# RWKV tiles passed between engines in halves, half of the softmax scaling on ScalarE, and new orders of work

## The chip, the cores and the metric

One Trainium2 chip, all 8 cores, one program. Each core gets 2 of the 16 sequences (256 positions by 256 channels) and never talks to the others. The metric is the device time of the slowest core in microseconds (us). The profile is one profiled execution, read on its slowest core, core 2.

## What is computed

Four residual layers over x of 16 x 256 x 256, all in float32, each with a layer norm in front:

```python
x = x + attention(_layernorm(x), ...)   # 16 heads of 128, 4 key/value groups, rope, causal softmax
x = x + ffn(_layernorm(x), ...)         # (silu(x @ gate.T) * (x @ up.T)) @ down.T, 256 -> 1024 -> 256
x = x + rwkv(_layernorm(x), ...)        # below
x = x + ffn(_layernorm(x), ...)         # the same weights again
# rwkv: h = layer_norm(x); hh = h shifted by one position
#   k, v, r = mixes of h and hh, each @ its weight
#   wkv = e2 * v / (e1 * aa + e2);  x = x + sigmoid(r) * wkv @ Wo.T
#   h = layer_norm(x);  kk, rr = mixes of h and hh
#   x = x + sigmoid(rr @ Wcr.T) * (silu(kk @ Wkey.T) @ Wval.T)
```

## The kernel before

**Tiling.** A sequence is 2 row blocks of 128 positions (`NB` = 2), and 256 channels are 2 chunks of 128 (`NK` = 2). The attention runs over 8 tiles `t` (a group of 4 heads for one sequence). A tile has three parts `u`: part 0 holds the scores of the first row block (128 keys), parts 1 and 2 those of the second row block (256 keys, two heads each). The probabilities lie in `probs`.

**Three products for one.** `products` (L204) multiplies float32 matrices as sums of a rounded "hi" and a rest "lo": hi\*hi, lo\*hi, hi\*lo. So whatever TensorE (PE) reads has been rounded by ScalarE (ACT) and had its rest taken by VectorE (DVE) or GpSimd (POOL). A tile goes PE, ACT, DVE and back to PE at each step.

**What sets the order.** Each engine runs a hand-written list of stages (`TENSOR_ORDER`, `SCALAR_ORDER`, `VECTOR_ORDER`, `GPSIMD_ORDER`), named kind.index.part, strictly in that order; waits are on semaphores. A stage whose input is late holds all behind it on its engine. The stages that matter here:

- ACT: `exps.t.u` (L865, exponentials with row sums), `phi` and `ohi` (L808, rounding transposed probabilities and sums), `wghi`, `wohi`, `fwhi`, `rwhi` (rounding weights), `silu.n.d` and `hhi.n.d` of the feed-forward of sequence n.
- DVE: `maxima`, `rinv.t.b` (L1070, reciprocal of the row sums), `norm.t.b` (L1077, scales the probabilities of row block b), `plo`, `olo`, `gate`, `hlo`.
- PE: `scores.t.u`, `turnp.t.u` (transposes of the probabilities, L634), `sums`, `out`, `up`, `down`, `warm` (matmuls on a tile of nothing, L771, that only keep PE busy).
- RWKV of sequence s: `ryhat`/`yhat` (normalised rows, L1021), `rturn` (PE transposes), `rshift` (ACT, L893), `diff` (L490), `mix.s.m` (L1144), `mixhi` (ACT, L903), `mixlo` (L470), `proj.s.m` (PE), `floor`, `wexp`, `rtanh`, `gr` (L1161), `ge` (L1165), `o` (L1172), `ohat` (ACT, L920), `orest` (L475), `rout` (PE), `yadd` (L1179), `key`, `cr`, `val`. Until now each is one hand-over of 128 x 512: the consumer waits for the whole.

In row block 1 (the second), `norm.t.1` is one DVE instruction over 128 x 1024, and `turnp.t.1` and `turnp.t.2` wait for it.

Of the kernel before, what the change touches and what calls it, by code (L numbers as in the profile page):

```python
# [89 lines left out]
def stages_of(text):  # L90
# [5 lines left out]
    warm.11 turnx.0 warm.11 project.0.0 project.0.1 warm.7 turnx.1 project.0.2 project.1.0 warm.9 warm.2  # L96
    turnq.0.0 warm.2 turnq.0.1 project.1.1 project.1.2 turnq.0.2 warm.5 warm.2 scores.0.0 scores.0.1 project.2.0
    project.2.1 scores.0.2 turnp.0.0 turnq.1.0 turnq.1.1 turnq.1.2 project.2.2 sums.0.0 project.3.0 scores.1.0
    turnp.0.1 turnp.0.2 scores.1.1 project.3.1 scores.1.2 turnq.2.0 turnq.2.1 project.3.2 sums.0.1 turnq.2.2
    project.4.0 turnp.1.0 scores.2.0 scores.2.1 turnp.1.1 turnp.1.2 out.0 project.4.1 scores.2.2 turnq.3.0  # L100
    turnq.3.1 turnq.3.2 project.4.2 sums.1.0 turnp.2.0 sums.1.1 scores.3.0 turnp.2.1 scores.3.1 project.5.0
    turnp.2.2 turnq.4.0 out.1 scores.3.2 turnq.4.1 sums.2.0 project.5.1 project.5.2 turnq.4.2 sums.2.1
    scores.4.0 scores.4.1 turnp.3.0 project.6.0 turnp.3.1 turnp.3.2 sums.3.0 out.2 scores.4.2 project.6.1
    turnq.5.0 project.6.2 turnq.5.1 turnq.5.2 sums.3.1 turnp.4.0 scores.5.0 turnp.4.1 turnp.4.2 project.7.0
    sums.4.0 out.3 scores.5.1 project.7.1 scores.5.2 sums.4.1 turnq.6.0 project.7.2 turnq.6.1 turnp.5.0
    turnq.6.2 out.4 turnp.5.1 turnp.5.2 sums.5.0 scores.6.0 scores.6.1 sums.5.1 turnq.7.0 scores.6.2 turnq.7.1
    turnq.7.2 out.5 turnp.6.0 turnp.6.1 scores.7.0 turnp.6.2 scores.7.1 fturn.0 sums.6.0 sums.6.1 up.0.0
    scores.7.2 up.0.1 out.6 turnp.7.0 turnp.7.1 turnp.7.2 up.0.2 up.0.3 down.0.0 sums.7.0 down.0.1 sums.7.1
    up.0.4 down.0.2 out.7 up.0.5 up.0.6 down.0.3 down.0.4 fturn.1 up.0.7 down.0.5 up.1.0 up.1.1 down.0.6
    down.0.7 up.1.2 down.1.0 up.1.3 down.1.1 up.1.4 rturn.0.0 down.1.2 up.1.5 down.1.3 up.1.6 down.1.4 up.1.7  # L110
    down.1.5 proj.0.0 down.1.6 down.1.7 proj.0.1 proj.0.2 rturn.1.0 warm.4.1 warm.8.1 rout.0 proj.1.0 warm.4.1
    rturn.0.1 proj.1.1 proj.1.2 key.0.0 key.0.1 key.0.2 rout.1 key.0.3 cr.0 val.0.0 rturn.1.1 val.0.1 val.0.2
    val.0.3 key.1.0 key.1.1 key.1.2 cr.1 fturn.2 key.1.3 val.1.0 up.2.0 up.2.1 up.2.2 val.1.1 up.2.3 down.2.0
    down.2.1 up.2.4 val.1.2 val.1.3 down.2.2 up.2.5 down.2.3 up.2.6 down.2.4 fturn.3 up.2.7 down.2.5 down.2.6
    up.3.0 up.3.1 up.3.2 down.2.7 up.3.3 down.3.0 down.3.1 up.3.4 down.3.2 up.3.5 up.3.6 down.3.3 up.3.7
# [8 lines left out]
    qhi.2.1 normalise.3.1 square.3.2 exps.1.1 vhi.3 qhi.2.2 ohi.0.1 exps.1.2 phi.1.0 normalise.3.2 square.4.0
    exps.2.0 phi.1.1 wghi.3.0 phi.1.2 normalise.4.0 square.4.1 exps.2.1 qhi.3.0 exps.2.2 qhi.3.1 qhi.3.2
    wghi.3.1 ohi.1.0 normalise.4.1 square.4.2 phi.2.0 ohi.1.1 vhi.4 square.5.0 phi.2.1 exps.3.0 phi.2.2 exps.3.1
    normalise.4.2 qhi.4.0 normalise.5.0 exps.3.2 ohi.2.0 qhi.4.1 square.5.1 qhi.4.2 wohi.2 square.5.2 ohi.2.1
    vhi.5 normalise.5.1 phi.3.0 normalise.5.2 square.6.0 phi.3.1 phi.3.2 exps.4.0 ohi.3.0 normalise.6.0
# [1148 lines left out]
```

## Time and profile before

| | |
|---|---|
| three timed runs | 278.01, 278.87, 306.63 us; median 278.87 |
| the profiled execution | 278.27 us, span of its slowest core 276.5 us |
| spans of the 8 cores | 273.8 to 276.5 us |
| granted TensorE clock, mean per core | 0.986 to 1.000 |

The span runs from the first to the last instruction of a core, so 1.8 us of the execution's time lie around it. Busy shares in the rows below are averages of a stretch; who is waited for is read from the chain and from single instructions.

### The profile page before, as it was taken

The page shows a single profiled execution, that of the slowest core. Times are in us where ns is not written, and L with a number is a line of the kernel's source. Part 1 is how long each engine was busy: PE and PEld are TensorE (multiplying, and loading weights), DVE is VectorE, ACT ScalarE, POOL GpSimd, SP SyncE. Part 2 cuts the span into 40 slices and gives each one's busy share as a digit, 9 for nine tenths or more (in the row PEclk, how much of TensorE's full clock was granted, in tenths as well). Part 3 has the DMA queues.
Part 4 walks back from the last instruction along what each step waited for, and adds up shares of the span by engine and source line. Part 5 has one row for each costly group of instructions (what it writes and reads, how often), then busy time and mean ns, then how long its engine had stood idle before and what let it go on. Part 6 is the DMA issues. An engine that isn't in the chain of part 4 may idle for free.

```text
span 276.5 us, 5495 instructions; the slowest of 8 cores (273.8 to 276.5 us)
## 1 busy us (share of the span) xinstructions
...
## 2 busy tenths in 40 slices
...
DMA packets 5290, 13.85 MB, mean 50 GB/s; under 512 B 656, under 2 KB 1936, under 8 KB 5264
## 3 DMA queue, kind: packets, MB, share of 16 engines
...
## 4 chain that ended last, share of the span: by engine, by line
PE 75%; DVE 10%; ACT 7%; issue 3%; DMA 2%; POOL 1%; SPq 0%; ACTq 0%
PE bank L204 63%; PE bank L607 5%; PE bank L634 4%; ACT sq L819 2%; DMA wg_raw<-w_group 2%; ACT qn L840 2%; DVE csum L991 1%; PE bank L565 1%; ACT probs L865 1%; DVE wg_lo L448 1%; DVE probs L1077 1%; PE bank L620 1%; PE bank L771 1%; ACT qT_hi L808 1%; DVE wg_raw L996 1%
## 5 line engine op out<-in xcount | busy, mean ns | idle before, releaser
L204 PE MATMUL bank<-xT_hi,fw_hi 128*128 128x256 f32 x128 | 36.2, 283 | 0.0
L204 PE MATMUL bank<-xT_lo,fw_hi 128*128 128x256 f32 x128 | 35.9, 280 | 0.0
L204 PE MATMUL bank<-xT_hi,fw_lo 128*128 128x256 f32 x128 | 35.9, 280 | 0.0
L865 ACT ACTIVATE probs<-bank,negmax 128x128 f32<-128x128 f32 (+1 forms) x64 | 28.4, 508 | 4.5 <-DVE negmax L1064 4.4
L879 ACT ACTIVATE f_h<-bank 128x256 f32<-128x256 f32 x32 | 12.2, 383 | 26.7 <-PE bank L204 24.3
L958 POOL TENSOR_TENSOR rstd<-ve,half 128x4 f32<-128x4 f32 (+1 forms) x24 | 28.0, 1169 | 1.9
L819 ACT ACTIVATE sq<-bank 128x128 bf16<-128x128 f32 x80 | 23.1, 362 | 7.2 <-PE bank L204 7.2
L1111 DVE TENSOR_TENSOR f_h<-f_h,bank 128x256 f32<-128x256 f32 x32 | 13.3, 417 | 18.4 <-ACT f_h L879 18.4
L204 PE MATMUL bank<-wg_hi,xT_hi 128*128 128x512 f32 (+1 forms) x64 | 23.4, 366 | 3.2 <-DVE xT_lo L1036 2.5
L840 ACT ACTIVATE qn<-bank,rstd 128x128 f32<-128x128 f32 x80 | 25.1, 448 | 0.5 <-DVE v_lo L1044 0.5
L204 PEld LDWEIGHTS bank<-xT_hi,fw_hi 128*128 128x128 f32 x128 | 24.1, 188 | 0.1
L204 PEld LDWEIGHTS bank<-xT_lo,fw_hi 128*128 128x128 f32 x128 | 24.1, 188 | 0.1
L204 PEld LDWEIGHTS bank<-xT_hi,fw_lo 128*128 128x128 f32 x128 | 24.1, 188 | 0.0
L485 POOL TENSOR_TENSOR f_h_lo<-f_h,f_h_hi 128x256 fp32r<-128x256 f32 x10 | 8.9, 891 | 35.0 <-ACT f_h_hi L884 35.0
L204 PE MATMUL bank<-wg_lo,xT_hi 128*128 128x512 f32 (+1 forms) x64 | 22.1, 346 | 0.0
L204 PE MATMUL bank<-wg_hi,xT_lo 128*128 128x512 f32 (+1 forms) x64 | 22.1, 345 | 0.0
L884 ACT CAST f_h_hi<-f_h 128x256 fp32r<-128x256 f32 x32 | 12.9, 405 | 12.7 <-PE bank L204 8.3
L819 ACT ACTIVATION_READ_ACCUMULATOR sq<-bank 128x1 f32 x80 | 20.4, 294 | 0.0
L771 PE MATMUL bank<-idle 128*128 128x512 bf16 x65 | 19.1, 448 | 1.3 <-POOL deps L975 1.3
L204 PE MATMUL bank<-qT_hi 128*128 128x128 f32 (+1 forms) x64 | 20.2, 316 | 0.0
L1036 DVE TENSOR_TENSOR pT_lo<-bank,pT_hi 128x512 fp32r<-128x512 f32 x24 | 16.2, 683 | 4.5 <-ACT pT_hi L808 4.5
L204 PE MATMUL bank<-fw_hi,f_h_hi 128*128 128x256 f32 x64 | 18.3, 286 | 0.3 <-DVE f_h_lo L485 0.3
...
## 6 DMA issues: line engine op xcount, KB each, us to landing
...
```

Source lines behind the costliest of these rows:

```text
L204: mm = pe.matmul(out, lhs[a], rhs[b], start=first and n == 0, stop=last and n == 2, skip_group_check=True)
L607: return pe.matmul(o, src, ident[:, :], start=clear, stop=False, is_transpose=True, skip_group_check=True)
L634: mm = pe.transpose(bank[:, h * P:(h + 1) * P], src, ident[:, :])
L771: pe.matmul(G[0][:, :] if tail else W[:, :], idle[:, 0:P], idle[:, :], start=True, stop=True, skip_group_check=True)
L819: a = act.activation(sq[:, u, h * D:(h + 1) * D], bank[:, at:at + D], ACT.Square, accum_out=ssum[:, u, h:h + 1])
L840: a = act.activation(qn[:, u, h * D:(h + 1) * D], bank[:, at:at + D], ACT.Copy, scale=rstd[:, u, h:h + 1])
L865: a = act.activation(probs[:, u, h * keys:(h + 1) * keys], bank[:, h * keys:(h + 1) * keys], ACT.Exp, bias=negmax[:, r:r + 1], accum_out=r ...
L879: act.activation(f_h[:, t % 2, :], G[t % 2][:, 0:SEQ], ACT.Silu).then_inc(silu, 1)
L884: act.copy(f_hs[0][:, d % 2, :], f_h[:, d % 2, :]).then_inc(h_hi, 1)
L958: pool.tensor_tensor(rstd[:, u, 0:n], ve[:, u, 0:n], half[:, 0:n], ALU.pow).then_inc(rstd_ready, 1)
L1036: dve.tensor_tensor(lo, turn_bank(use)[:, 0:width], hi.bitcast(F32), ALU.subtract).then_inc(turned_lo[use[0]], 1)
L1111: dve.tensor_tensor(h, h, G[t % 2][:, SEQ:2 * SEQ], ALU.mult).then_inc(h_made, 1)
```

## The change

1. **Scaling of the second row block.** `norm.t.1` leaves DVE. A new ACT stage `even.t` scales `probs` head by head, four ACTIVATEs of 128 x 256 with the reciprocal as scale. `norm.t.0` stays on DVE.
2. **Halves.** In the RWKV layer (`rshift`, `diff`, `mix`, `mixhi`, `mixlo`, `rtanh`, `gr`, `ge`, `o`, `ohat`, `orest`) each stage signals per 256 columns, and `project_mix`, `by_rows` and `key` run the chunk k outermost, waiting for one chunk at a time. The layer norms' `apply` signals per row block, and `turn` waits per row block. The number of matmuls of a product is unchanged.
3. **New orders** on all four engines. Warm-up matmuls go from 65 to 63, placed anew. `norm` falls from 16 to 8 stages on DVE, which takes over 3 `wglo`, 3 `first`, 2 `rotate` and 5 `hlo` from POOL.

```diff
-                    dve.tensor_tensor(pr, pr, by, ALU.mult).then_inc(p_ready, 1)
+                    dve.tensor_tensor(pr, pr, by, ALU.mult).then_inc(p_ready[b], 1)
...
+                def even(t, _):
+
+                    act.wait_ge(r_ready, NB * t + 2)
+                    for h in range(REP):
+                        pr = probs[:, 1 + h // 2, (h % 2) * SEQ:(h % 2 + 1) * SEQ]
+                        a = act.activation(pr, pr, ACT.Copy, scale=rinv[:, REP + h:REP + h + 1])
+                    a.then_inc(p_ready[1], 1)
...
         def o_rest(eng, s, _):
-            eng.wait_ge(rs[s]["o_hi"], 1)
-            eng.tensor_tensor(mixs[s][2][1][:, :, :], mixf[s][:, SLOT_O, :, :], mixs[s][2][0][:, :, :].bitcast(F32),
-                              ALU.subtract).then_inc(split("orest", s)[0], 1)
+            for k in range(NK):
+                eng.wait_ge(rs[s]["o_hi"], k + 1)
+                eng.tensor_tensor(mixs[s][2][1][:, k, :], mixf[s][:, SLOT_O, k, :], mixs[s][2][0][:, k, :].bitcast(F32),
+                                  ALU.subtract).then_inc(split("orest", s)[0], 1)
...
-                def by_rows(o, lhs, rhs):
-                    for b in range(NB):
-                        for k in range(NK):
+                def by_rows(o, lhs, rhs, *ready):
+                    for k in range(NK):
+                        pe.wait_ge(*part_of(*ready, k))
+                        for b in range(NB):
...
-    rwhi.0 fxhi.0 ohi.6.0 exps.7.0 ohi.6.1 exps.7.1 exps.7.2 silu.0.0 silu.0.1 hhi.0.0 rwhi.1 phi.7.0 phi.7.1
...
+    turnp.6.0 turnp.6.1 scores.7.0 turnp.6.2 sums.6.0 scores.7.1 fturn.0 sums.6.1 up.0.0 up.0.1 scores.7.2
+    turnp.7.0 up.0.2 out.6 turnp.7.1 down.0.0 turnp.7.2 down.0.1 up.0.3 sums.7.0 sums.7.1 up.0.4 down.0.2 out.7
...
+    silu.0.0 exps.7.1 silu.0.1 exps.7.2 hhi.0.0 even.7.0 phi.7.0 hhi.0.1 silu.0.2 phi.7.1 hhi.0.2 phi.7.2 rwhi.2
```

**Place 1: ScalarE, from the end of the attention into the first feed-forward.** `probs,rowsum` are the `exps` of tile 7, `f_h` the `silu`, `pT_hi` the `phi`. Before:

```order
L865 ACTIVATE probs,rowsum<-bank6,negmax 128x128 x4
L808 CAST oT_hi<-bank2 128x512
L865 ACTIVATE probs,rowsum<-bank5,negmax 128x256 x2
L865 ACTIVATE probs,rowsum<-bank6,negmax 128x256 x2
L879 ACT_TABLE_LOAD
L879 ACTIVATE f_h<-bank0 128x256
L879 ACTIVATE f_h<-bank1 128x256
L884 CAST f_h_hi<-f_h 128x256
L803 CAST rw_hi<-rw_raw 128x1024
L808 CAST pT_hi<-bank3 128x512
```

After (the line before these is the other `oT_hi` of tile 6):

```order
L897 ACT_TABLE_LOAD
L897 ACTIVATE f_h<-bank0 128x256
L883 ACT_TABLE_LOAD
L883 ACTIVATE probs,rowsum<-bank5,negmax 128x256 x2
L897 ACT_TABLE_LOAD
L897 ACTIVATE f_h<-bank1 128x256
L883 ACT_TABLE_LOAD
L883 ACTIVATE probs,rowsum<-bank6,negmax 128x256 x2
L902 CAST f_h_hi<-f_h 128x256
L872 ACTIVATE probs<-probs,rinv 128x256 x4
L818 CAST pT_hi<-bank3 128x512
L902 CAST f_h_hi<-f_h 128x256
```

Two `silu` have moved in among the `exps`; another table load follows right behind the last row shown, so there are five where there was one.

**Place 2: VectorE in the RWKV layer, from the first layer's statistics of sequence 1 to the rest of o of sequence 0.** `ri0` and `mixf0` are sequence 0, `yh1` is the normalised input (and later the difference) of sequence 1. Before:

```order
L1161 SCALAR_TENSOR_TENSOR ri0<-th0,ri0 128x512
L1021 TENSOR_SCALAR yh1<-x,r_mv1,r_rstd1 128x256 x2
L1165 TENSOR_TENSOR ri0<-ri0,e20 128x512
L1172 TENSOR_TENSOR mixf0<-bank7,ri0 128x512
L490 TENSOR_TENSOR yh1<-hT1 128x512
L475 TENSOR_TENSOR mix02_lo<-mixf0,mix02_hi 128x512
L1144 SCALAR_TENSOR_TENSOR mixf1<-yh1,cols,hT1 128x256 x4
L1179 SCALAR_TENSOR_TENSOR y0<-bank2,y0 128x512
```

After:

```order
L1186 SCALAR_TENSOR_TENSOR ri0<-th0,ri0 128x256 x2
L1192 TENSOR_TENSOR ri0<-ri0,e20 128x256 x2
L1043 TENSOR_SCALAR yh1<-x,r_mv1,r_rstd1 128x256 x2
L1200 TENSOR_TENSOR mixf0<-bank7,ri0 128x256 x2
L484 TENSOR_TENSOR mix02_lo<-mixf0,mix02_hi 128x256 x2
L500 TENSOR_TENSOR yh1<-hT1 128x256 x2
L1168 SCALAR_TENSOR_TENSOR mixf1<-yh1,cols,hT1 128x256 x2
L1207 SCALAR_TENSOR_TENSOR y0<-bank2,y0 128x512
```

The chain of o of sequence 0 now stands ahead of sequence 1's difference, the second product with `e20` ahead of `yh1`, and one `mix` instead of two ahead of `y0`. On ScalarE the `ohat` (`mix02_hi`) has moved ahead of `rshift.1.0` in the same way.

**Place 3: ScalarE in the start-up, from the second `xhi` on.** `wo_hi`, `fw_hi`, `wg_hi` round weights, `sq` and `qn` belong to the query/key norms. Before:

```order
L795 CAST wo_hi<-wo_raw 128x1024
L819 ACTIVATE sq,ssum<-bank0 128x128 x2
L791 CAST wg_hi<-wg_raw 128x768
L828 CAST v_hi<-bank0 128x256
L819 ACTIVATE sq,ssum<-bank1 128x128 x4
L799 CAST fw_hi<-fw_raw 128x1024 x2
L840 ACTIVATE qn<-bank0,rstd 128x128 x2
L840 ACTIVATE qn<-bank1,rstd 128x128 x4
L799 CAST fw_hi<-fw_raw 128x1024
L808 CAST qT_hi<-bank4 128x512
L819 ACTIVATE sq,ssum<-bank0 128x128 x4
L808 CAST qT_hi<-bank2 128x512
```

After:

```order
L829 ACTIVATE sq,ssum<-bank0 128x128 x2
L809 CAST fw_hi<-fw_raw 128x1024
L838 CAST v_hi<-bank0 128x256
L829 ACTIVATE sq,ssum<-bank1 128x128 x4
L850 ACTIVATE qn<-bank0,rstd 128x128 x2
L801 CAST wg_hi<-wg_raw 128x768
L809 CAST fw_hi<-fw_raw 128x1024
L818 CAST qT_hi<-bank4 128x512
L850 ACTIVATE qn<-bank1,rstd 128x128 x4
L829 ACTIVATE sq,ssum<-bank0 128x128 x4
L818 CAST qT_hi<-bank2 128x512
L801 CAST wg_hi<-wg_raw 128x768
```

Ahead of `qhi.0.2` (the `qT_hi` of 128x256 that comes soon after both pieces) stand one `wohi`, one `fwhi` and `square.1.2` fewer, and one `wghi` more.

## Rows read from the trace of the kernel before

**Rows 1.** Busy time by stretch; columns stand in the first line, x counts instructions.

```profile
core 2: us, PE busy (x) PEld busy (x) DVE busy (x) ACT busy (x) POOL busy (x), PEclk, DMA share, GB/s
30.00:45.00 15.00, 14.52 (x101) 12.01 (x99) 14.53 (x25) 15.00 (x66) 9.95 (x12) 1.00 0.16 53
45.00:65.00 20.00, 18.93 (x132) 16.51 (x130) 18.92 (x32) 19.33 (x83) 17.55 (x17) 1.00 0.01 2
65.00:190.00 125.00, 124.95 (x965) 117.76 (x966) 108.44 (x210) 91.77 (x313) 58.69 (x54) 1.00 0.12 37
190.00:206.40 16.40, 12.77 (x89) 9.76 (x88) 14.24 (x39) 7.87 (x14) 5.33 (x5) 1.00 0.00 1
206.40:271.00 64.60, 64.58 (x540) 64.25 (x540) 35.76 (x86) 29.33 (x63) 11.47 (x13) 1.00 0.02 5
```

**Rows 2.** Chain that ended last, from 196 us on: start, us, what.

```profile
196.12 0.66 PE bank L565 x4
196.78 2.59 PE bank L771 x12
...
200.97 0.69 DVE y L1179
...
206.38 3.10 PE bank L204 x24
...
251.93 18.55 PE bank L204 x156
```

**Rows 3.** Timeline of VectorE in the RWKV layer: start, us, instruction.

```profile
187.76 0.42 DVE L485 TENSOR_TENSOR f_h_lo<-f_h,f_h_hi 128x256 fp32r<-128x256 f32 x1
...
195.33 0.73 DVE L1021 TENSOR_SCALAR yh<-x,r_mv,r_rstd 128x256 f32<-128x256 f32 x2 [0.59 <-POOL r_rstd L967]
...
198.54 0.69 DVE L475 TENSOR_TENSOR mix_lo<-mixf,mix_hi 128x512 fp32r<-128x512 f32 x1
```

**Rows 4.** Timeline of ScalarE around the RWKV layer.

```profile
172.03 0.71 ACT L884 CAST f_h_hi<-f_h 128x256 fp32r<-128x256 f32 x2
...
196.88 1.02 ACT L893 ACTIVATE hT<-bank,cols 128x256 f32<-128x256 f32 x2 [2.94 <-PE bank L565]
197.79 0.61 ACT L920 CAST mix_hi<-mixf 128x512 fp32r<-128x512 f32 x1
```

**Rows 5.** Timeline of ScalarE, 53 to 62 us.

```profile
53.14 1.12 ACT L791 CAST wg_hi<-wg_raw 128x768 fp32r<-128x768 f32 x1
53.87 0.58 ACT L819 ACTIVATE sq<-bank 128x128 bf16<-128x128 f32 x1
...
61.83 0.85 ACT L808 CAST pT_hi<-bank 128x512 fp32r<-128x512 f32 x1
```

**Rows 6.** Timeline of VectorE: the scaling of tile 1 and of tile 7.

```profile
62.64 2.35 DVE L1077 TENSOR_TENSOR probs<-probs,rinv 128x1024 f32<-128x1024 f32 x1
...
150.08 1.23 DVE L1077 TENSOR_TENSOR probs<-probs,rinv 128x1024 f32<-128x1024 f32 x1
```

**Rows 7.** Timeline of ScalarE, 142 to 152 us.

```profile
142.53 1.05 ACT L803 CAST rw_hi<-rw_raw 128x1024 fp32r<-128x1024 f32 x1
143.48 0.59 ACT L873 CAST xT_hi<-bank 128x512 fp32r<-128x512 f32 x1
...
144.68 0.38 ACT L865 ACTIVATE probs<-bank,negmax 128x128 f32<-128x128 f32 x1
...
146.06 0.61 ACT L808 CAST oT_hi<-bank 128x512 fp32r<-128x512 f32 x1
...
148.81 0.48 ACT L865 ACTIVATE probs<-bank,negmax 128x256 f32<-128x256 f32 x1 [1.23 <-DVE negmax L1064]
...
149.85 1.28 ACT L879 ACT_TABLE_LOAD   x1
151.15 0.66 ACT L879 ACTIVATE f_h<-bank 128x256 f32<-128x256 f32 x2
```

**Rows 8.** Timeline of TensorE: transposes of tiles 6 and 7.

```profile
141.34 0.62 PE L634 MATMUL bank<-ident,probs 128*128 128x128 f32 x4
...
151.91 1.47 PE L634 MATMUL bank<-ident,probs 128*128 128x128 f32 x12
```

More of the change, by code:

```diff
@@ L95 @@
 TENSOR_ORDER = stages_of("""
[L96 to L115, printed above, removed]
@@ L116 @@
-    down.3.4 down.3.5 down.3.6 down.3.7
+    warm.11 warm.5 turnx.0 warm.11 project.0.0 project.0.1 warm.7 turnx.1 project.0.2 project.1.0 warm.9
+    turnq.0.0 project.1.1 turnq.0.1 turnq.0.2 project.1.2 scores.0.0 scores.0.1 project.2.0 project.2.1
+    scores.0.2 turnp.0.0 turnq.1.0 warm.2 turnq.1.1 project.2.2 turnq.1.2 sums.0.0 warm.2 project.3.0 scores.1.0
+    turnp.0.1 turnp.0.2 scores.1.1 project.3.1 scores.1.2 turnq.2.0 turnq.2.1 sums.0.1 turnq.2.2 project.3.2
+    project.4.0 turnp.1.0 scores.2.0 out.0 turnp.1.1 turnp.1.2 scores.2.1 project.4.1 turnq.3.0 scores.2.2
@@ new lines @@
+    turnp.5.1 turnp.5.2 scores.6.0 scores.6.1 sums.5.0 sums.5.1 scores.6.2 turnq.7.0 turnq.7.1 turnq.7.2 out.5
+    turnp.6.0 turnp.6.1 scores.7.0 turnp.6.2 sums.6.0 scores.7.1 fturn.0 sums.6.1 up.0.0 up.0.1 scores.7.2
+    turnp.7.0 up.0.2 out.6 turnp.7.1 down.0.0 turnp.7.2 down.0.1 up.0.3 sums.7.0 sums.7.1 up.0.4 down.0.2 out.7
+    up.0.5 up.0.6 down.0.3 down.0.4 fturn.1 up.0.7 down.0.5 up.1.0 down.0.6 up.1.1 down.0.7 up.1.2 down.1.0
+    up.1.3 down.1.1 rturn.0.0 up.1.4 up.1.5 down.1.2 down.1.3 up.1.6 down.1.4 up.1.7 down.1.5 proj.0.0 down.1.6
```

266 lines of the change are left out of this document (146 added, 120 removed).

## Prediction, made before the changed kernel ran

> **What bounds the kernel now.** I read the busy time by stretch first, then the chain that ended last, then the timelines of single engines. In the stretches the reader is to see two long ones that TensorE fills: 124.95 of 125 us from 65 to 190, and 64.58 of 64.60 from 206.4 to 271 [rows 1]. An engine made faster there gives nothing; a stage that comes late there costs its full delay. What can be won lies in two places.
>
> The first is the start-up. ScalarE is busy 15.00 of 15 us and then 19.33 of 20, VectorE 14.53 and 18.92 [rows 1]. TensorE is fed by these two, and it reaches the transposes of tile 1's second row block (`turnp.1.1`) when VectorE's scaling, 2.35 us from 62.64, has ended at about 65.0 [rows 6].
>
> The second is the RWKV layer between 190 and 206.4, where TensorE is busy 12.77 of 16.40 us [rows 1]. The chain shows that even this is flattering, since 2.59 us of it are 12 warm-up matmuls [rows 2].
>
> **The halves.** Take o of sequence 0. Before, VectorE's `yh` of sequence 1 (two instructions, 0.73 us from 195.33) is followed by `ge` and `o`, ScalarE rounds o only at 197.79, after `hT` which took 1.02 us, and the rest is taken at 198.54 and ends at 199.23 [rows 3, 4]. `rout` starts on it. After, `ge` stands ahead of `yh`, so `o` can start when `yh` ends, at 196.06. An instruction of 128x256 took 0.42 us on VectorE against 0.69 for 128x512, and a pair of roundings took 0.71 us on ScalarE [rows 3, 4]. So the first half is multiplied by 196.5, rounded by 196.9 and its rest taken by 197.3, the second half about 0.35 us behind: `rout` starts 1.9 us earlier. The price of halving is small: two times 0.42 less about 0.08 of overlap, for 0.69, is 0.1 us a stage.
>
> Not all of the 1.9 us reach the end. `yadd` now waits for VectorE's own queue (difference and first mix of sequence 1, both behind the rest of o), until about 199.45 where it stood at 200.97 [rows 2]: 1.5 us earlier. Behind its statistics stand two more mixes, each 0.8 us, so `yhat` moves by about 0.9. Then the halves help again. `proj.1.1` started at 206.38, waiting for a rest [rows 2], and can now start on a half at about 204.3. But `key.0.0` hangs on the chain of sequence 0's second norm (transposes, `hT`, difference, mix, rounding, rest), behind the two long exponentials, and comes about 1.5 us earlier; and `rout.1` needs `o` of sequence 1 behind another mix and a rounding, and comes some 1.2 us earlier. I take 1.3 us for the whole layer. The bounds are 0.3 us (only `proj.1.2` still gained, and the two `klo` that move to POOL in reversed order hold up `val.0.0`, for which I find 0.5 us of slack) and 2.0 us (the shift of `proj.1.1` kept whole).
>
> **The scaling on ScalarE, in the start-up.** The trace has no ACTIVATE from `probs` to `probs` at 128x256 with a scale per row. The nearest are the roundings of that size, 0.71 us for two, and `hT`, which also has a scale and a bias, 1.02 us for two [rows 4]. Four of them are 1.4 to 2.0 us; I take 1.5, since no bias is read and both ends are in SBUF as with the roundings. Off VectorE go 1.23 us a tile in most tiles and 2.35 in tile 1 [rows 6].
>
> What decides is what ScalarE must do before `turnp.1.1`. Comparing the orders, the stages up to and with `even.1` are those that before stood up to and with `exps.1.2`, plus `even.0`, one rounding of weights (`wghi.3.0`) and `even.1` itself. Before, that list ended when the next rounding started, at 61.83, and a rounding of 128x768 holds the engine from 53.14 to 53.87, 0.73 us [rows 5]. Since ScalarE is full, the new list ends at 61.83 + 1.5 + 0.73 + 1.5 = 65.6, where VectorE's scaling ended at 65.0: `turnp.1.1` is 0.6 us later. In return TensorE has by then done `out.0` instead of `scores.2.1`. A matmul of 256 columns takes 18.55 / 156 = 0.119 us [rows 2], so `out.0`, 24 matmuls, takes 2.8 us, and `scores.2.1` with six and its mask about 0.85. TensorE is ahead by 1.95 - 0.6 = 1.3 us when it becomes the bound. The bounds: 0.3 us at 2.0 us per `even`, and 1.9 if ScalarE's moved weight roundings also close small gaps.
>
> In the full stretch `even` lies beside TensorE's work: ScalarE was busy 91.77 of 125 us [rows 1], and six more `even` make it 101. I cost it at nothing there; if that cover were gone each tile would cost up to its 1.5 us.
>
> **The orders, where the attention ends.** Here I see a loss. Before, ScalarE ran all `exps` of tile 7 and then the first `silu`, with one table load of 1.28 us [rows 7]. Now `silu.0.0` and `silu.0.1` stand between the `exps`, and five loads stand where one stood; four of them are ahead of `even.7`, for which `turnp.7.1` waits. ScalarE's way from the end of `phi.6.2`, at 142.53: `exps.7.0` 1.38 (144.68 to 146.06), a wait for and the rounding of the transposed input 0.5, weights 0.95 (142.53 to 143.48), two roundings of 128x512 together 1.0, four loads at 1.30 from start to start 5.2, two `silu` 0.66, two `exps` of two heads at 1.0 each (148.81 to 149.85) 2.0, one rounding 0.3, `even.7` 1.5; together 13.5, so 156.0 [rows 7]. TensorE's way from `turnp.6.2`, which starts at 141.34 [rows 8], to `turnp.7.1` by the new order: two `turnp` and `fturn` 1.35, `sums` 0.7 and 1.4, three `up` 4.2, two `scores` 1.7, `out.6` 2.8; together 12.15, so 153.5, and 0.3 more since `turnp.7.0` waits for VectorE behind the first `silu`. It then stands for 156.0 - 153.8 = 2.2 us. Before, all twelve transposes ran from 151.91 without a wait. Every stage behind is full, so the 2.2 us go to the end. Bounds: 0, if ScalarE finds `exps.7.0` and the weights done earlier than this, and 2.7 with `even` at 2.0.
>
> The same row shows how a load ends: it starts at 149.85, and the next ACTIVATE starts at 151.15, 0.02 us behind its end [rows 7]. The Trainium skill ("ScalarE: Activation LUTs", What ACT_TABLE_LOAD costs) gives each switch a drain of about 1.38 us beside a load of 1.28, 2.66 us in all. By that page four switches would hold `even.7` 5.5 us longer, and the sum below would be 283.4 us instead; I go by the row.
>
> **The sum.** 276.5 us of span, less 1.3 in the start-up, plus 2.2 at the end of the attention, less 1.3 in RWKV, is 276.1. The profiled execution took 1.8 us more than its span, which gives 277.9 us. It took 278.27 itself, and the median of the runs shown is 278.87: a forecast of no change that a measurement of this kernel could tell, which I put at about 2% (5.6 us) either way.
>
> **The rivals.**
>
> *The loads are hidden.* `even.7` comes in time and TensorE never waits: 277.9 - 2.2 = 275.7 us. For it: some of ScalarE's work ahead of the loads waits only for TensorE, and TensorE may itself arrive later. Against: 5.2 us of loads stand beside a way of TensorE that leaves ScalarE only 12 us for 8.3 of other work.
>
> *The scaling becomes the bound (slower).* `norm.t.1` ran on VectorE straight behind the reciprocal; `even.t` stands in a strict queue behind roundings and norms of other tiles. If it comes 1 us late in each of the six tiles of the full stretch, the time is 277.9 + 6 = 283.9 us, and already with 0.2 us a tile it passes the kernel before. It decides from the point where ScalarE runs behind scores by more than TensorE's stages between `scores.t.2` and `turnp.t.1`. For it: ScalarE at 101 of 125 us. Against: by the new order 5.4 to 11 us of TensorE's stages lie between these two in tiles 2 to 6.
>
> *The halves give nothing*, because VectorE, at 14.24 of 16.40 us in that stretch [rows 1], pays 0.1 us for some 25 halved stages and loses what the hand-overs win: 277.9 + 1.3 = 279.2 us.
>
> *Each switch drains*, the page's rule as a mechanism here: the first ACTIVATE behind a load starts later by as much again as the load, 4 x 1.28 = 5.1 us more for `even.7`, 283.0 us. Against it is the gap of 0.02 us.
>
> **How the numbers follow.** Forecast 0.45; loads hidden 0.22; scaling late 0.14; halves nothing 0.12; drain 0.03; the remaining 0.04 is for stalls that I have not found. The likeliest is 277.9. The range goes down to 274.4, where the loads are hidden and both gains stand at their upper bounds (276.5 - 1.9 - 2.0 + 1.8), and up to 281.0, which takes in the halves giving nothing and the scaling late by half a microsecond a tile. Over 2% faster (below 273.3) needs more than all bounds together: 0.05. Over 2% slower (above 284.4) needs the scaling late by more than 1 us a tile, or the drain with something else: 0.05. The same: 0.90.
>
> **What would show it.** The start-up step is right if `turnp.1.1` starts near 65.6 with `out.0` done. The load step is right if TensorE stands about 2 us before the second transposes of tile 7, put down to ScalarE's `probs`, and wrong if the table loads end before TensorE arrives. `even` is sized right if its four ACTIVATEs take 1.5 us. The halves are right if `rout.0` starts nearly 2 us nearer to `yh` of sequence 1, and if TensorE's idle and warm-up time in that layer falls by some 1.3 us. The whole is wrong if TensorE shows waits for `probs` in tiles 2 to 6.

## The result, and the profile after

| | before | after |
|---|---|---|
| median of 20 runs each | 277.95 us | 279.19 us |
| profiled execution: span of the slowest core | 276.5 us (core 2) | 277.5 us (core 4) |
| spans of the 8 cores | 273.8 to 276.5 us | 274.7 to 277.5 us |

The ratio is 1.0046, with a 95% interval from 1.0036 to 1.0055: slower by 1.3 us, where the forecast of 277.9 stood a third of a per cent under its kernel before. The time lies in the range, but on the other side of no change. In some executions, before and after alike, the cores of a die show a mean granted clock of 0.81 to 0.90 and the time is 4% or more longer; the ratios leave these out, and `e13_rwhi`, with only two others (279.51 and 281.66 us), has none. The page of the kernel after, its spans and busy times:

```profile
span 277.5 us, 5559 instructions; the slowest of 8 cores (274.7 to 277.5 us)
PE 258.8 (93%) x1916; PEld 235.5 (85%) x1919; DVE 210.0 (76%) x463; ACT 199.7 (72%) x643; POOL 97.4 (35%) x112
```

The stretches that answer to [rows 1], on core 4 after (start:end, length, busy time of PE, PEld, DVE, ACT and POOL with counts, then the granted clock and the DMA's share and rate):

```profile
65.00:140.00 75.00, 74.97 (x566) 69.74 (x564) 65.09 (x119) 71.55 (x275) 44.49 (x46) 1.00 0.09 26
140.00:165.00 25.00, 22.47 (x158) 20.78 (x157) 16.19 (x29) 23.41 (x47) 2.07 (x2) 0.93 0.34 107
165.00:190.00 25.00, 25.00 (x214) 25.00 (x213) 18.89 (x54) 12.28 (x31) 7.64 (x7) 1.00 0.01 2
190.00:206.00 16.00, 14.88 (x111) 12.70 (x110) 13.99 (x46) 8.71 (x20) 6.40 (x8) 1.00 0.01 2
```

TensorE is as full as before from 65 to 140, though ScalarE beside it is busy 71.55 of 75 us. The hole is in the second row: 2.5 us without work, and a clock of 0.93. ScalarE on the same core, at the place of [rows 7]:

```profile
145.39 1.28 ACT L897 ACT_TABLE_LOAD   x1
146.68 0.38 ACT L897 ACTIVATE f_h<-bank 128x256 f32<-128x256 f32 x1
147.09 1.28 ACT L883 ACT_TABLE_LOAD   x1
148.38 0.47 ACT L883 ACTIVATE probs<-bank,negmax 128x256 f32<-128x256 f32 x1
...
149.42 1.28 ACT L897 ACT_TABLE_LOAD   x1
...
151.12 1.28 ACT L883 ACT_TABLE_LOAD   x1
...
153.32 0.40 ACT L902 CAST f_h_hi<-f_h 128x256 fp32r<-128x256 f32 x1
153.68 1.71 ACT L872 ACTIVATE probs<-probs,rinv 128x256 f32<-128x256 f32 x4
```

Four loads of 1.28 us stand ahead of the four ACTIVATEs of `even.7` (L872), as the order said. TensorE at `turnp.7.1`, first on core 3, then on core 4, answers to [rows 8]:

```profile
154.00 0.66 PE L645 MATMUL bank<-ident,probs 128*128 128x128 f32 x4 [2.38 <-ACT probs L872]
...
154.62 0.28 PE L205 MATMUL bank<-fw_lo,f_h_hi 128*128 128x256 f32 x1
```

```profile
155.44 1.12 PE L645 MATMUL bank<-ident,probs 128*128 128x128 f32 x4 [2.39 <-ACT probs L872]
...
156.56 0.41 PE L205 MATMUL bank<-fw_lo,f_h_hi 128*128 128x256 f32 x1
```

Both wait the same 2.4 us. But on core 4 the same transposes then take 1.12 us instead of 0.66, and a product 0.41 instead of 0.28. Windows of 2 us on core 4 show the granted clock beside it (ahead of the last two columns):

```profile
152.00:154.00 2.00, 1.04 (x9) 0.84 (x8) 0.54 (x3) 1.99 (x7) 0.00 (x0) 1.00 0.00 0
154.00:156.00 2.00, 0.56 (x3) 0.57 (x4) 2.00 (x3) 2.00 (x6) 0.00 (x0) 0.84 0.00 0
156.00:158.00 2.00, 2.00 (x11) 2.00 (x10) 1.60 (x4) 1.97 (x4) 0.00 (x0) 0.50 0.00 0
158.00:160.00 2.00, 2.00 (x16) 2.00 (x15) 1.93 (x4) 1.96 (x4) 0.00 (x0) 0.80 0.00 0
```

After the stall the clock falls to 0.50, its lower level of 1.2 GHz, and is back at 1.00 from 160 on. It does so on cores 1, 4 and 7; on the other five it stays at 1.00. These three end at 277.2, 277.5 and 277.1 us; of the others only core 2, which was late from the start, is as slow (277.3), and the rest are at 275.0 or less.

TensorE's work falls into three stretches between landmarks that every run here has: the start of `project.0.2` (the first product of 256 columns), of `turnp.6.0`, of `fturn.1`, and the end of the span. Medians over the cores, with the cores that stand apart:

| kernel | `project.0.2` to `turnp.6.0` | `turnp.6.0` to `fturn.1` | `fturn.1` to the end | ratio to before [95%] |
|---|---|---|---|---|
| before | 116.6 (115.4 to 116.6) | 29.8 | 107.7 | 1 |
| after | 115.1 | 33.0; three cores 34.2 to 34.5 | 105.4 | 1.0046 [1.0036, 1.0055] |
| e3_fill | 115.2 | 33.0 to 33.4 | 105.4 | 1.0004 [0.9988, 1.0021] |
| e1_one_load | 115.4 | 32.1 | 105.5 | 0.9978 [0.9963, 0.9993] |
| e2_tile7_dve | 115.2 | 34.0 to 34.8 | 105.5 | 1.0110 [1.0081, 1.0139] |
| e7_tiles01_dve | 116.3 | 33.0; five cores 34.3 | 105.5 | 1.0132 [1.0110, 1.0155] |
| e4_halves | 116.3 | 29.8 | 107.0; three cores 108.4 to 108.8 | 1.0024 [1.0004, 1.0043] |
| e14_halves_warm | 115.9 | 29.8 | 107.0 | 0.9979 [0.9967, 0.9992] |
| e10_orders | 116.6 | 29.8 | 108.6 | 1.0041 [1.0027, 1.0054] |
| e6_old_head | 116.1 | 29.8 | 106.3 | 0.9951 [0.9932, 0.9970] |
| b1_grouped | 115.2 | 31.1 | 105.5 | 0.9937 [0.9915, 0.9960] |
| b3_grouped | 115.2 | 30.1 | 105.5 | 0.9907 [0.9885, 0.9929] |
| b4_grouped_start | 118.7 | 30.1 | 105.5 | 1.0007 [0.9982, 1.0033] |

The change wins 1.5 us in the start-up and 2.3 behind `fturn.1`, and loses 3.2 us at the end of the attention, or 4.5 where the clock falls. The first stretch holds seven warm-up matmuls fewer than before, five of which now stand ahead of `project.0.2`; the median start of that stage over the cores is 21.3 to 21.9 us in the runs with the old order there and 21.4 to 22.1 with the new, so they do not delay it visibly.

The start-up's 1.5 us does not all arrive. `project.0.2` itself starts anywhere from 20.3 to 24.1 us, depending on the core and the execution. In the kernel before, a core that was late there made up some of it (core 2, the slowest: 23.11 us, then 115.86). Of the 13 cores that started behind 22.0 us in the five runs with that order, 11 took 115.9 us or less; with the new order the stretch is 115.0 to 115.3 on all cores but one of the changed kernel, late or not. Why the old order absorbs a late start was not settled. Between the late cores that end last the gain is 0.8 us.

### The profile page after: what moved, and what is told of

It reads as the page before. It is cut to its first block, busy times and chain, and to the rows that moved or that the text cites. A ratio compares the mean times of both kernels' runs of the same rounds, so it can differ in the third digit from the quotient of the medians.

```text
span 277.5 us, 5559 instructions; the slowest of 8 cores (274.7 to 277.5 us)
## 1 busy us (share of the span) xinstructions
PE 258.8 (93%) x1916; PEld 235.5 (85%) x1919; DVE 210.0 (76%) x463; ACT 199.7 (72%) x643; POOL 97.4 (35%) x112
## 4 chain that ended last, share of the span: by engine, by line
PE 70%; ACT 12%; DVE 7%; DMA 4%; issue 3%; POOL 2%; SPq 0%; ACTq 0%; DVEq 0%; POOLq 0%
PE bank L205 60%; PE bank L618 5%; PE bank L645 3%; ACT probs L883 2%; DMA wg_raw<-w_group 2%; DMA rw_raw<-w_rwkv 2%; ACT sq L829 2%; DVE mixf L1168 1%; PE bank L631 1%; ACT L883 1%; ACT L897 1%; ACT qn L850 1%; PE bank L576 1%; ACT wo_hi L805 1%; ACT fw_hi L809 1%
## 5 line engine op out<-in xcount | busy, mean ns | idle before, releaser
L883 ACT ACTIVATE probs<-bank,negmax 128x128 f32<-128x128 f32 (+1 forms) x64 | 29.7, 567 | 0.1
L850 ACT ACTIVATE qn<-bank,rstd 128x128 f32<-128x128 f32 x80 | 27.1, 525 | 0.5 <-POOL rstd L980 0.5
L829 ACT ACTIVATE sq<-bank 128x128 bf16<-128x128 f32 x80 | 25.1, 463 | 1.6 <-PE bank L205 1.6
L980 POOL TENSOR_TENSOR rstd<-ve,half 128x4 f32<-128x4 f32 (+1 forms) x24 | 24.9, 1037 | 1.9
L205 PEld LDWEIGHTS bank<-xT_hi,fw_hi 128*128 128x128 f32 x128 | 24.1, 189 | 0.1
L205 PEld LDWEIGHTS bank<-xT_lo,fw_hi 128*128 128x128 f32 x128 | 24.1, 188 | 0.1
L205 PEld LDWEIGHTS bank<-xT_hi,fw_lo 128*128 128x128 f32 x128 | 24.1, 189 | 0.0
L829 ACT ACTIVATION_READ_ACCUMULATOR sq<-bank 128x1 f32 x80 | 22.7, 395 | 0.0
L205 PE MATMUL bank<-wg_hi,xT_lo 128*128 128x512 f32 (+1 forms) x64 | 22.1, 345 | 0.0
L205 PE MATMUL bank<-wg_lo,xT_hi 128*128 128x512 f32 (+1 forms) x64 | 22.1, 345 | 0.0
L883 ACT ACTIVATION_READ_ACCUMULATOR probs<-bank,negmax 128x1 f32 x64 | 19.8, 352 | 0.0
L978 POOL TENSOR_TENSOR ve<-ssum,deps 128x4 f32<-128x4 f32 (+1 forms) x24 | 7.6, 316 | 34.1 <-ACT sq L829 34.0
L205 PE MATMUL bank<-fw_hi,f_h_hi 128*128 128x256 f32 x64 | 18.9, 296 | 0.3 <-DVE f_h_lo L494 0.3
```

Source lines behind the costliest of these rows:

```text
L205: mm = pe.matmul(out, lhs[a], rhs[b], start=first and n == 0, stop=last and n == 2, skip_group_check=True)
L829: a = act.activation(sq[:, u, h * D:(h + 1) * D], bank[:, at:at + D], ACT.Square, accum_out=ssum[:, u, h:h + 1])
L850: a = act.activation(qn[:, u, h * D:(h + 1) * D], bank[:, at:at + D], ACT.Copy, scale=rstd[:, u, h:h + 1])
L883: a = act.activation(probs[:, u, h * keys:(h + 1) * keys], bank[:, h * keys:(h + 1) * keys], ACT.Exp, bias=negmax[:, r:r + 1], accum_out=r ...
L978: pool.tensor_tensor(ve[:, u, 0:n], ssum[:, u, 0:n], deps[:, 0:n], ALU.add).then_inc(var_ready, 1)
L980: pool.tensor_tensor(rstd[:, u, 0:n], ve[:, u, 0:n], half[:, 0:n], ALU.pow).then_inc(rstd_ready, 1)
```

## The experiments

### The clock behind the stall

`e3_fill` keeps the stall and gives TensorE something to do in it:

```diff
+                def fill(count, _):
+                    pe.wait_ge(s_exp, U * NT - 1)
+                    for _ in range(count):
+                        pe.matmul(ACC[:, :], idle[:, 0:P], idle[:, :], start=True, stop=True, skip_group_check=True)
...
-    turnp.7.0 up.0.2 out.6 turnp.7.1
+    turnp.7.0 up.0.2 out.6 fill.10 turnp.7.1
```

> The changed kernel plus ten matmuls on an idle tile, into a bank that nobody reads, between out.6 and turnp.7.1: TensorE works through its stall instead of standing. Theory A (cores 1, 4 and 7 lost 1.2 us behind the stall because their granted clock fell in it): even.7 comes as late as before, turnp.7.1 starts at the same distance from turnp.6.0, but the granted clock is 1.00 on all cores from 154 to 165, turnp.7.1 to fturn.1 is 15.3 us on all of them, and the slowest core ends about 1.2 us earlier: ratio to the kernel before 0.999 to 1.002. Theory B (the lower clock on those cores has another cause than the stall): it still falls to about 0.5 on some, and the ratio stays 1.0046.

TensorE on core 1, which had lost its clock in the profiled execution of the changed kernel:

```profile
152.32 2.33 PE L788 MATMUL bank<-idle 128*128 128x512 bf16 x10
154.86 0.66 PE L646 MATMUL bank<-ident,probs 128*128 128x128 f32 x4 [0.21 <-ACT probs L879]
```

`turnp.7.1` starts no earlier, yet its transposes take 0.66 us, the granted clock is 1.00 on all eight cores from 140 to 165, and no core takes more than 33.4 us to `fturn.1`. The ratio fell by 0.42%, 1.2 us, and the two intervals do not touch. Theory A holds: the stall's second price is the clock, and ten matmuls that compute nothing remove it.

### The table loads, or the scaling

`e1_one_load` takes the two `silu` from between the `exps`, so that one load stands where five stood, and moves forward what feeds them:

```diff
-    silu.0.0 exps.7.1 silu.0.1 exps.7.2 hhi.0.0 even.7.0 phi.7.0
+    exps.7.1 exps.7.2 even.7.0 silu.0.0 silu.0.1 hhi.0.0 phi.7.0
...
-    maxima.7.1 rinv.7.0 fxlo.0 olo.6.0 olo.6.1 gate.0.0 norm.7.0 maxima.7.2 rwlo.1 rinv.7.1 gate.0.1
+    maxima.7.1 maxima.7.2 rinv.7.0 fxlo.0 olo.6.0 olo.6.1 norm.7.0 rinv.7.1 rwlo.1 gate.0.0 gate.0.1
...
-    scores.7.1 fturn.0 sums.6.1 up.0.0 up.0.1 scores.7.2
-    turnp.7.0 up.0.2 out.6 turnp.7.1 down.0.0 turnp.7.2
+    scores.7.1 scores.7.2 fturn.0 sums.6.1 up.0.0 up.0.1
+    turnp.7.0 out.6 turnp.7.1 turnp.7.2 up.0.2 down.0.0
```

> The changed kernel with one place re-ordered: in tile 7 ScalarE does all three exps, then even.7, then the two silu (one table load where five stand), with the scores, maxima and reciprocal of tile 7 moved forward to feed them and up.0.2, down.0.0 behind the transposes. Theory A (the four extra table loads hold even.7, TensorE stands 2.4 us and its granted clock falls in it): no wait for probs above 0.5 us at turnp.7.1, granted clock at 1.00 from 140 to 165 on all cores, turnp.6.0 to fturn.1 30 to 31 us where it was 33.0 to 34.3; ratio to the kernel before 0.991 to 0.995. Theory B (the loads only fill time in which ScalarE waits, the queue ahead of even.7 or even.7 itself sets the stall): the wait at turnp.7.1 stays above 1.5 us and the ratio is 1.002 to 1.005.

The wait at `turnp.7.1` is gone on all cores and no clock falls. What left ScalarE's way to `even.7` is four loads, 5.1 us, and with them two `silu` and a rounding, about 1 us; the run does not part the two. The loads are by far the larger share, and they made the stall. Theory A's other numbers were missed, the way to `fturn.1` by 1 us (32.1 where 30 to 31 was expected) and the ratio by 0.3%, since two other waits had stood behind it. TensorE on core 7:

```profile
152.02 1.03 PE L645 MATMUL bank<-ident,probs 128*128 128x128 f32 x8
...
156.51 0.39 PE L205 MATMUL bank<-fw_hi,f_h_hi 128*128 128x256 f32 x1 [1.05 <-DVE f_h_lo L494]
```

Its waits over the whole span (us in total, times, the longest):

```profile
PE bank L205 <- DVE f_h_lo L494: 1.3, 2, 1.1
...
PE bank L631 <- ACT probs L883: 0.6, 1, 0.6
```

On VectorE `hlo.0.1`, for which TensorE waited 1.1 us, stood behind two rests of weights of 1.22 us each.

`e2_tile7_dve` asks the reverse, with the loads kept and the scaling of tile 7 given back to VectorE:

```diff
-    silu.0.1 exps.7.2 hhi.0.0 even.7.0 phi.7.0
+    silu.0.1 exps.7.2 hhi.0.0 phi.7.0
...
-    rinv.7.1 gate.0.1
+    rinv.7.1 norm.7.1 gate.0.1
```

> The changed kernel with the scaling of row block 2 of tile 7 back on VectorE (norm.7.1 for even.7), the table loads left where they are. It splits the stall of 2.4 us before turnp.7.1. Theory A (the loads ahead of exps.7.2 make it, even.7 adds little): VectorE's scaling takes 0.7 to 1.2 us where the four ACTIVATEs took 1.71 and the rounding hhi.0.0 (0.4 us) is no longer ahead of it, so 1.2 to 1.7 us of wait stay, put down to VectorE's probs; ratio to the kernel before 1.001 to 1.003. Theory B (it is the move of the scaling to ScalarE that makes the stall): the wait falls under 0.5 us, ratio 0.997 or less.

```profile
153.04 1.23 DVE L1101 TENSOR_TENSOR probs<-probs,rinv 128x1024 f32<-128x1024 f32 x1
154.19 0.42 DVE L1135 TENSOR_TENSOR f_h<-f_h,bank 128x256 f32<-128x256 f32 x1
```

The stall fell only from 2.4 to 1.9 us, more than the 1.2 to 1.7 that theory A expected to stay. So the loads and what stands between them carry it, as theory A said, and `even.7` adds half a microsecond. The ratio was missed by far (1.0110 where 1.001 to 1.003 was expected). `gate.0.1` now stands behind those 1.23 us, `hlo` comes late by another wait of 1.1 us on four of the cores, and on the four others the granted clock is 0.81 to 0.88 from 156 to 165. That is 1.0 us more to `fturn.1` where the clock held. It is not all of the ratio, which rests on three executions: the slowest core of the profiled one also took 116.9 us ahead of `turnp.6.0`, and why is open. A mend that moves 1.2 us onto an engine whose next instruction is awaited costs what it saves.

`e13_rwhi` moves one rounding of weights, which waited 0.53 us for its DMA, behind `exps.7.0`:

```diff
-    phi.6.0 phi.6.1 rwhi.0 phi.6.2 exps.7.0 fxhi.0
+    phi.6.0 phi.6.1 phi.6.2 exps.7.0 rwhi.0 fxhi.0
```

> The changed kernel with one move: ScalarE's rounding rwhi.0, which waited 0.53 us for its DMA ahead of phi.6.2, goes behind exps.7.0. Theory A (that wait is part of the 0.8 us by which turnp.6.0 to turnp.7.1 grew beside the stall): the way from turnp.6.0 to fturn.1 on cores with an undisturbed clock falls from 33.0 to about 32.5 us and the ratio to the kernel before from 1.0046 to 1.001 to 1.004. Theory B (ScalarE's four loads decide alone; the wait is absorbed by the stall): even.7 ends at the same distance from turnp.6.0, 33.0 us stay.

On cores 4 to 7 `turnp.6.0` to `fturn.1` took 33.8 us, 0.8 more, with the same 2.4 us of stall; on cores 2 and 3, whose clock fell behind it, 35.1. (Cores 0 and 1, at a mean clock of 0.89, are not read.) Both theories miss: behind `exps.7.0` the rounding of 1.07 us stands ahead of `fxhi.0`, which rounds the input of `up.0.0`. The DMA wait was not worth its removal there.

### The RWKV layer: halves and order

`e4_halves` is the changed kernel's code with all orders of the kernel before; `e10_orders` the reverse, the code before with its own orders up to `fturn.1` and the changed kernel's behind; `e6_old_head` has both behind `fturn.1`. At the place where the two orders are joined, the last two have a wait of 0.64 us for `f_h_lo` that neither parent has.

> The halves alone: the code of the changed kernel with all four orders of the kernel before, so without the scaling on ScalarE. Theory A (the halves themselves shorten the RWKV layer, as predicted by 1.3 us): fturn.1 to the end 106.0 to 107.0 us where it was 107.7, ratio 0.994 to 0.998. Theory B (the halves pay only with the new order, in which ge stands ahead of yh; by themselves they cost 0.1 us a stage in VectorE's queue): fturn.1 to the end 107.5 to 108.5, ratio 0.999 to 1.003.

> The kernel before, in its own code without halves, with its own orders up to fturn.1 and the orders of the changed kernel behind it: the tail's order without the halves. Its twin with halves took 105.7 us from fturn.1 to the end less its own splice stall of 0.64, the halves with the old order took 106.9 to 107.0 on undisturbed cores, the kernel before 107.7 to 107.8. Theory A (order and halves need each other; ge ahead of yh pays only where o goes over in halves): 107.3 to 108.3 us from fturn.1 to the end, ratio 0.999 to 1.002. Theory B (they add: halves 0.8, order 1.2): 106.5 to 107.2, of which 0.64 is the splice stall, ratio 0.996 to 0.998.

> The orders of the kernel before up to the fourth down of the second half of FFN block 0 (up.0.6, fturn.1 and all ahead of them, with VectorE scaling row block 2), then the orders and the halves of the changed kernel to the end. Theory A (three independent pieces: start-up -0.5 or less, end of attention +3 to +4.5, RWKV -2.3 us): turnp.6.0 to fturn.1 29.8 us, fturn.1 to the end 105.4, ratio 0.990 to 0.993. Theory B (the RWKV gain is slack that the later arrival gave to VectorE and ScalarE, so it goes when the attention ends in time): fturn.1 to the end 107 or more, ratio 0.997 to 1.001.

Halves alone win 0.8 us (107.0 on the five cores whose clock held), the order alone nothing (108.6 - 0.64 = 108.0, where the kernel before takes 107.7), both together 2.0 to 2.3 (106.3 - 0.64 = 105.7, and 105.4 in the changed kernel). Order and halves need each other. `e6_old_head` also beats both kernels, as theory A said, but by 0.5%, not 0.7 to 1.0.

In `e4_halves` cores 1, 2 and 6 give back more than the halves win. TensorE on core 6, and windows there:

```profile
203.92 0.41 PE L576 MATMUL bank<-ident,yh 128*128 128x128 f32 x2 [1.31 <-DVE yh L1043]
204.56 0.44 PE L576 MATMUL bank<-ident,yh 128*128 128x128 f32 x2 [0.23 <-DVE yh L1043]
205.77 0.55 PE L205 MATMUL bank<-mix_hi,rw_hi 128*128 128x256 f32 x1 [0.77 <-DVE mix_lo L478]
```

```profile
204.00:206.00 2.00, 1.00 (x5) 0.56 (x6) 2.00 (x6) 0.96 (x3) 1.06 (x2) 0.86 0.00 0
206.00:208.00 2.00, 2.00 (x10) 2.00 (x11) 2.00 (x7) 1.88 (x5) 0.00 (x0) 0.50 0.00 0
```

The products came sooner, the warm-up matmuls between them stayed four, and TensorE stood longer at `rturn.0.1`. `e14_halves_warm` makes them nine:

```diff
-    proj.0.2 rturn.1.0 warm.4.1 warm.8.1 rout.0 proj.1.0 warm.4.1
+    proj.0.2 rturn.1.0 warm.4.1 warm.8.1 rout.0 proj.1.0 warm.9.1
```

> e4_halves (halves with the orders of the kernel before) with nine idle matmuls instead of four ahead of rturn.0.1: 1.07 us more of TensorE's wait for yh is worked through, nothing else is moved. In e4_halves TensorE stood 1.31, 0.23 and 0.77 us around rturn.0.1 and on cores 1, 2 and 6 its granted clock fell to 0.50 behind it. Theory A (that fall takes back what the halves win, 0.8 us on undisturbed cores): the clock stays at 1.00 from 200 to 212 on all cores, fturn.1 to the end is 106.9 to 107.2 us on all of them (108.4 to 108.8 on three before), ratio to the kernel before 0.995 to 0.999. Theory B (the clock falls for another reason, or the halves alone win nothing): some cores keep 108.4 or more, ratio 1.001 to 1.003.

The same two windows on core 6 of it:

```profile
204.00:206.00 2.00, 0.92 (x5) 0.40 (x4) 2.00 (x6) 0.57 (x2) 1.44 (x3) 1.00 0.00 0
206.00:208.00 2.00, 1.85 (x16) 1.88 (x17) 2.00 (x7) 2.00 (x5) 0.00 (x0) 1.00 0.00 0
```

Five idle matmuls turn a kernel that is slower than before (1.0024) into one that is faster (0.9979). All cores take 106.9 to 107.4 us, and the granted clock is 1.00 on all of them from 200 to 212.

### The start-up

`e7_tiles01_dve` gives the scaling of tiles 0 and 1 back to VectorE:

```diff
-    even.0.0 ohi.0.0
+    ohi.0.0
...
-    fwhi.4 even.1.0
+    fwhi.4
...
-    rinv.0.1 qlo.1.1
+    rinv.0.1 norm.0.1 qlo.1.1
...
-    rinv.1.1 rotate.3.1
+    rinv.1.1 norm.1.1 rotate.3.1
```

> The changed kernel with the scaling of row block 2 of tiles 0 and 1 back on VectorE, everything else left: what the scaling on ScalarE is worth in the start-up. Theory A (it took VectorE's 2.35 us off the way to turnp.1.1): VectorE's scaling comes late again, TensorE waits for probs about 1 to 2 us before turnp.1.1, and from project.0.2 to turnp.6.0 it takes 116 to 117 us where the changed kernel took 115.1; ratio 1.006 to 1.011. Theory B (the gain of 1.5 us there is that of the order alone: out.0 in front and fewer warm-ups): project.0.2 to turnp.6.0 stays at 115.1 and the ratio at 1.004 to 1.005.

```profile
47.66 0.39 PE L631 MATMUL bank<-low 128*128 128x512 bf16 x1 [0.99 <-DVE qT_lo L1058]
```

116.3 us, as theory A wanted, but by another wait. TensorE waits 1.0 us for `qT_lo` of tile 1 at 48 to 51 us (the line is core 3), as VectorE does `norm.0.1` first; at `turnp.1.1` there is no wait. So the scaling costs 1.2 us on VectorE where it stands straight behind its reciprocal. The kernel before had `norm.0.1` behind both `qlo` of tile 1, a place that was not tried with the new orders, so how the start-up's gain divides between the scaling and the order stays open. The ratio is worse than the 1.2 us make it. In the profiled execution five cores had their clock below 1.00 behind the stall where it was three, and core 0 started `project.0.2` at 23.90; whether that is all of the rest was not settled.

### Towards a version that beats both

`b1_grouped` is `e1_one_load` with its two leftover waits mended, `b3_grouped` moves one rounding more. The diff is that of `b3_grouped` against `e1_one_load`; in `b1_grouped`, `rwhi.0` stands between `phi.6.2` and `exps.7.0`. On VectorE `fwlo.5` goes behind `plo.7.2` and `rwlo.0` behind `gate.0.6`; the diff leaves these two lines out.

```diff
-    turnp.6.2 sums.6.0 scores.7.1 scores.7.2 fturn.0 sums.6.1
+    turnp.6.2 sums.6.0 scores.7.1 fturn.0 scores.7.2 sums.6.1
...
-    up.0.2 down.0.0 down.0.1 up.0.3
+    up.0.2 down.0.0 up.0.3 down.0.1
...
-    gate.0.1 hlo.0.0 fwlo.5 rwlo.0 hlo.0.1 plo.7.0
+    gate.0.1 hlo.0.0 hlo.0.1 plo.7.0
...
-    phi.6.0 phi.6.1 rwhi.0 phi.6.2 exps.7.0 fxhi.0
+    phi.6.0 phi.6.1 phi.6.2 exps.7.0 rwhi.0 fxhi.0
```

> The changed kernel with tile 7's ScalarE work grouped as in e1_one_load, and what that run left mended: rwhi.0 behind phi.6.2, scores.7.2 behind fturn.0 (its wait of 0.45 us for the exponentials), fwlo.5 and rwlo.0 behind hlo.0.1 on VectorE and down.0.1 behind up.0.3 (its wait of 1.05 us for f_h_lo). If these waits stood on TensorE's way, turnp.6.0 to fturn.1 takes 30.2 to 30.8 us where it took 32.1, and the ratio to the kernel before is 0.991 to 0.994; if they only move on to the next hand-over, it stays above 31.5 and at 0.996 or more.

> b1_grouped with rwhi.0 behind exps.7.0 on ScalarE instead of between phi.6.2 and exps.7.0. b1_grouped left one wait of TensorE at the end of the attention, 0.96 us at scores.7.2 for the bank that exps.7.0 reads, and the rounding of 1.05 us stands just ahead of exps.7.0. If that rounding is the wait, it is gone, turnp.6.0 to fturn.1 takes 30.1 to 30.3 us (31.1 before the move), and the ratio to the kernel before is 0.989 to 0.992. If the bank is late for another reason, 31.1 stays and 0.9937.

`b1_grouped` ended between its two cases: the wait for `f_h_lo` was gone, and a wait of 0.96 us for the bank of `exps.7.0` had taken its place. With `rwhi.0` behind `exps.7.0` that went too. `b3_grouped` takes 30.1 us to `fturn.1` on all cores, 0.3 more than the kernel before, keeps both gains of the change, and has a ratio of 0.9907: the fastest here, by 2.6 us over the kernel before. The move that cost `e13_rwhi` 0.8 us wins 1.0 here, where `scores.7.2` stands behind `fturn.0` and waits for that bank.

`b4_grouped_start` then tried TensorE's waits for `m` in the start-up, where it stands 0.57 and 0.49 us for the tables' products:

```diff
-    turnp.0.0 turnq.1.0 warm.2 turnq.1.1 project.2.2 turnq.1.2 sums.0.0 warm.2
+    turnp.0.0 project.2.2 turnq.1.0 turnq.1.1 turnq.1.2 sums.0.0
```

> b3_grouped with one more move on TensorE in the start-up: project.2.2 directly behind turnp.0.0 and the two warm.2 around turnq.1.0 to sums.0.0 left out (four idle matmuls). The changed kernel waits there 0.57 and 0.49 us for the tables' products m, though TensorE is ahead of the kernel before by 2 us at that point. Theory A (those waits and warm-ups are on the path, as TensorE is never idle again from there to the attention's end): project.0.2 to turnp.6.0 falls from 115.1 to 114.0 to 114.5 us, ratio 0.985 to 0.989. Theory B (ScalarE, which is full there, sets the pace): 115.1 stays, and new waits for qT_lo or probs appear before turnp.1.1.

```profile
41.68 0.58 PE L205 MATMUL bank<-wg_hi,xT_hi 128*128 128x256 f32 x1 [2.73 <-ACT qn L850]
```

```profile
40.00:42.00 2.00, 0.32 (x1) 0.32 (x2) 2.00 (x4) 2.00 (x10) 1.35 (x2) 0.74 0.00 0
42.00:44.00 2.00, 2.00 (x11) 2.00 (x11) 1.06 (x3) 0.54 (x3) 1.09 (x2) 0.50 0.00 0
44.00:46.00 2.00, 2.00 (x11) 2.00 (x11) 0.00 (x0) 0.00 (x0) 0.00 (x0) 0.50 0.00 0
```

Neither theory: theory A's gain is missing, and 118.7 us is more than the 115.1 of theory B, by another wait than B named. `project.2.2` writes a bank that ScalarE has still to read, and TensorE stands 2.73 us where it had stood 0.57 and 0.49. On core 3 the granted clock is 0.50 behind it while VectorE and ScalarE run dry, as they wait for TensorE's slowed products, and on seven of eight cores it is below 1.00 from 40 to 60. Core 1, whose clock held, took 117.0 us to `turnp.6.0`: 1.8 us is the price without the clock, and the others took 118.2 to 119.2. The whole gain of `b3_grouped` is gone.

## Why the prediction was wrong

**Start-up, -1.3.** Nearly right: 1.5 us between the landmarks on five of the cores, inside the bounds of 0.3 and 1.9, and `out.0` stood where it was said. Before, TensorE stood 0.97 us for the scaling at `turnp.1.1` on six of the eight cores; after, on none. On core 2, first before, then after:

```profile
65.05 1.09 PE L634 MATMUL bank<-ident,probs 128*128 128x128 f32 x8 [0.97 <-DVE probs L1077]
```

```profile
67.14 1.03 PE L645 MATMUL bank<-ident,probs 128*128 128x128 f32 x8
```

Counted from the start of `project.0.2`, `turnp.1.1` came at 43.4 us, where the forecast of 65.6 means 42.5. TensorE's own work in front bounds it, though narrowly: on core 3 `even.1` ended at 64.50 and `turnp.1.1` started at 64.64. The four ACTIVATEs of `even.1` took 2.26 us there, above the bound of 2.0. What the step missed is that the kernel before lets a late core catch up and the changed one does not: between the slowest cores it is 0.8.

**The scaling in the full stretch, 0.** Right: TensorE has no wait for `probs` in tiles 2 to 6, though ScalarE was busy 95% from 65 to 140. The slower rival fell.

**End of the attention, +2.2.** This is the step that failed, and it decided the sign: with the clock held, `e3_fill` has a ratio of 1.0004. The stall was 2.4 us at the named place, put down to the named tile; of the four `even` ACTIVATEs, taken as 1.5 us, the trace shows 1.71. But the term priced the stall as its length alone and put the clock behind it at nothing, without a reason. The way to `fturn.1` grew by 3.2 us on five cores and by 4.4 to 4.7 on three. 1.2 to 1.3 us of that is the granted clock at 0.50 behind the stall, shown by `e3_fill`; it should have been asked of every stall that the sum leaves standing. Of the other 0.8 only 0.1 is idle time; the rest lies in matmuls that start a little later behind one another (the largest step, 0.3 us, at `sums.6.0` behind `fturn.0`). No run isolated it; all but 0.3 of it is gone in `b3_grouped`.

**RWKV, -1.3.** Under-sized: 2.3 us, above the upper bound of 2.0. `e4_halves`, `e10_orders` and `e6_old_head` show that the order and the halves together make it. By the chain, `rout.0` was to start 1.9 us nearer to `yh`; it did:

```profile
198.51 0.73 DVE L1043 TENSOR_SCALAR yh<-x,r_mv,r_rstd 128x256 f32<-128x256 f32 x2
199.16 0.75 DVE L1200 TENSOR_TENSOR mixf<-bank,ri 128x256 f32<-128x256 f32 x2
200.11 0.76 DVE L484 TENSOR_TENSOR mix_lo<-mixf,mix_hi 128x256 fp32r<-128x256 f32 x2 [0.20 <-ACT mix_hi L942]
```

TensorE takes it at 200.68, 2.2 us behind the start of `yh`, against 199.28 - 195.33 = 3.95 before [rows 2, 3]: 1.8 us nearer. My discount of a third for later hand-overs was the error; the gain at `rout.0` arrived whole, and 0.5 more. TensorE's time without work behind `fturn.1` fell by 1.5 us on core 3 (107.90 - 100.57 = 7.3 to 105.40 - 99.55 = 5.9), near the 1.3 that the prediction named as its sign. The other 0.8 is not in the gaps, and no run shows where it comes from.

**The sum.** With the sizes that the slowest cores show, -0.8 + 4.5 - 2.3 = +1.4 us. The slowest core after also started `project.0.2` 0.4 us earlier than the slowest before (22.70 and 23.11), which gives the measured +1.0 in the spans; the ratio says +1.3. Of the rivals, hidden loads, idle halves and late scaling are refuted. The drain is refuted too: the ACTIVATE behind each load starts 0.01 us after its end (145.39 + 1.28 = 146.67, next at 146.68), and each load starts 0.02 to 0.03 us after the instruction ahead of it. The Trainium skill ("ScalarE: Activation LUTs", What ACT_TABLE_LOAD costs) has the load at 1.28 us, and there the trace agrees; the drain of 1.38 us that it adds for each switch appears at none of the four. The same section of the Trainium skill gives an ACTIVATE with one pointer operand for its scale 186 + 93 + 0.833 ns a column, which for four of 256 columns overlapping by 93 ns comes to an estimate of 1.69 us, beside the 1.71 measured at tile 7 and the 1.5 that I took from the nearest rows. That the rival of the idle halves stood at 279.2 us, the measured median, is chance: the halves with their order won 2.3 us.
